# One scatter-addition per expert tile, with waits read from a table made on the chip

**Trace summary.** One profiled execution on the slowest core, in us unless ns is written; L12 is line 12 of the kernel. 1 busy time (PEld: TensorE's weight loads), 2 busy tenths in 40 slices (PEclk: granted clock), 3 DMA queues, 4 the chain that ended last, 5 costly groups with the idle time before them and its releaser, 6 DMA issues.

```text
span 1440.0 us, 35206 instructions
## 1 busy us (share of the span) xinstructions
PE 1316.5 (91%) x8422; PEld 1144.4 (79%) x8423; DVE 1091.5 (76%) x4421; ACT 817.4 (57%) x3092; POOL 779.1 (54%) x719
## 2 busy tenths in 40 slices
PE   7999999999868999999978899999998489999994
PEld 3678999999763788888868798888887469988883
DVE  0468999999993577766647699999999867677663
ACT  0338777777751466655534677777787334444441
POOL 1311344444552488888875124443445638888887
PEclk9999999999985899999999999999999789999998
DMA  5201222223443277777771012212244347777776
GB/s 148 66 6 37 68 75 76 75 68 123 144 143 110 47 110 107 108 107 105 107 133 19 22 50 75 75 58 74 75 148 133 118 72 108 106 110 107 106 105 73
DMA packets 119358, 129.51 MB, mean 90 GB/s; under 512 B 14033, under 2 KB 110289, under 8 KB 119249
## 3 DMA queue, kind: packets, MB, share of 16 engines
q0 software_dynamic: 47040, 54.55, 25.8%
q1 hardware_dynamic: 72208, 73.68, 16.7%
HBM read 61.00 MB, written 67.17 MB: 89 GB/s over the span
## 4 chain that ended last, share of the span: by engine, by line
PE 27%; DVE 27%; issue 18%; POOL 16%; DMA 9%; ACT 2%; POOLq 1%; SPq 0%; DVEq 0%; ACTq 0%
POOL x_between L1374 7%; POOL out L1374 7%; DVE EX L974 6%; DMA out<-yt,spot 4%; DVE nmx L930 3%; DMA x_between<-yt,spot 3%; PE SC L503 3%; DVE PTl L920 3%; PE SC L543 2%; PE YB L551 2%; PE SC L551 2%; PE SC L552 2%; PE SC L553 2%; DVE xn L1026 2%; PE YB L553 2%
## 5 line engine op out<-in xcount | busy, mean ns | idle before, releaser
L784 ACT ACTIVATE EX<-SC,nmx 128x77 f32<-128x77 f32 x1024 | 319.4, 346 | 51.7 <-DVE nmx L930 51.6
L1374 POOL DMA_INDIRECT out<-yt,spot x142 | 220.4, 1552 | 64.0 <-issue 37.6
L1374 POOL DMA_INDIRECT x_between<-yt,spot x142 | 221.1, 1557 | 48.7 <-issue 38.7
L784 ACT ACTIVATION_READ_ACCUMULATOR EX<-SC,nmx 128x1 f32 x1024 | 233.2, 228 | 0.0
L551 PE MATMUL YB<-VW,PTh 128*128 128x256 f32 x640 | 202.2, 316 | 4.0 <-DVE PTl L920 2.1
L1344 POOL TENSOR_TENSOR rstd<-vre,neghalf 128x1 f32<-128x1 f32 x64 | 35.1, 549 | 289.2 <-DVE vre L1074 289.2
L552 PE MATMUL YB<-VW,PTh 128*128 128x256 f32 x640 | 186.1, 291 | 0.0
L553 PE MATMUL YB<-VW,PTl 128*128 128x256 f32 x640 | 186.0, 291 | 0.0
L1352 POOL DMA_INDIRECT expert_rows_in<-xn,slot x128 | 139.7, 1091 | 65.5 <-DVE xn L1084 36.5
L1237 DVE SCALAR_TENSOR_TENSOR spot<-far,tok,spare 128x1 uint32<-128x1 f32 x284 | 60.1, 218 | 122.8 <-DMA x_between<-yt,spot 63.9
L772 ACT ACTIVATE PTh<-PT 128x512 fp32r<-128x512 f32 (+1 forms) x192 | 102.8, 545 | 87.5 <-PE PT L567 87.5
(11 more groups left out here) (220 smaller groups left out, 3799.7 us busy)
## 6 DMA issues: line engine op xcount, KB each, us to landing
xgt<-expert_rows_in SPq DMA_DIRECT2D x142, 132.0 KB
Wraw<-in_up SPq DMA_DIRECT2D x16, 512.0 KB, 4.6
Wraw<-in_dn SPq DMA_DIRECT2D x16, 512.0 KB, 5.6
xin<-in_x SPq DMA_DIRECT2D x32, 128.0 KB, 2.1
xr<-in_x SPq DMA_DIRECT2D x32, 128.0 KB, 2.5
x_between<-x SPq DMA_DIRECT2D x32, 128.0 KB, 2.4
xin<-x_between SPq DMA_DIRECT2D x32, 128.0 KB, 2.0
xr<-x_between SPq DMA_DIRECT2D x32, 128.0 KB, 2.5
```

Of the source, the lines that this page charges most:

```text
L784: m = f(EX[:, q, h * NKEY:(h + 1) * NKEY], SC[g][:, k:k + NKEY], ACT.Exp, bias=nmx[:, q, h:h + 1], accum_out=esum[:, q, h:h + 1])
L1374: g.indirect_dma_start(out=x, out_offset=bass.IndirectOffsetOnAxis(ap=spot[:, k, t.slot(4), :], axis=0), in_=yt[:, t.slot(4), :], in_offse ...
```

**Old kernel.**

| | before |
|---|---|
| median of 3 runs | 1443.46 us (1441.16 to 1443.55) |
| the profiled execution: its time, its span | 1441.84 us, 1440.0 us |
| TensorE busy | 1316.5 us, 91% |
| VectorE busy | 1091.5 us, 76% |
| ScalarE busy | 817.4 us, 57% |
| GpSimd busy | 779.1 us, 54% |
| GpSimd indirect additions (L1374) | 284, 441.5 us busy |
| packets of the software DMA queue | 47040, 54.55 MB |

**Reference program.**

```python
# top-2 of 8 experts per token; combine weight is 0 for the other six
combine = zeros((T, E)).at[arange(T)[:, None], top_idx].add(weights)
h = act(einsum('td,edf->etf', xt, w1))      # relu squared in layer 0, gelu in layer 1; f = 512
y = einsum('etf,efd->etd', h, w2)
x = x + tanh(g_ffn) * einsum('te,etd->td', combine, y)
```

**Modification.** Each tile makes one indirect addition of its 128 rows, whichever of its tokens' results they are. GpSimd waits before the addition of a tile for that of two tiles back, and for that of the preceding tile against a number from a table, `tadd`: for a tile whose expert is the preceding tile's, the number of additions that are already due before that one; for a tile that begins another expert, 16 more, so that the preceding tile's addition must have landed. VectorE makes `tadd` in the table phase, from counts that GpSimd writes ahead of it. The comparison of experts that chose between the two additions (`top_e`, `far`) is gone, and there are 4 x 128 spare rows in place of 8 x 128.

```diff
-SPARE = 2 * 4 * P
+SPARE = 4 * P
-        TAB = 26
-        META = 8
+        TAB = 28
+        META = 5
 # VectorE, table phase
+                after(25)
+                v.tensor_tensor(turned[:, 1:MT], texpP[0:1, 1:MT], texpP[0:1, 0:MT - 1], ALU.is_gt).then_inc(tab_d, 1)
+                after(27)
+                dve.wait_ge(m_by, 4 * (l + 1))
+                v.scalar_tensor_tensor(out=tadd[:, 1:MT], in0=turned[:, 1:MT], scalar=16.0, in1=added_by[:, 0:MT - 1],
+                                       op0=ALU.mult, op1=ALU.add).then_inc(tab_d, 1)
 # VectorE, per tile
-                        v.tensor_tensor(top_e[:, o, :], meta[:, M_E:M_E + 1], meta[:, M_E + 1:M_E + 2],
-                                        ALU.max).then_inc(m_meta, 1)
...
-                        v.tensor_scalar(far[:, o, 0:1], top_e[:, o, :], texpP[:, row], NOWHERE,
-                                        ALU.is_equal, ALU.mult).then_inc(m_meta, 1)
-                        v.tensor_scalar(far[:, o, 1:2], top_e[:, o, :], texpP[:, row], NOWHERE,
-                                        ALU.is_gt, ALU.mult).then_inc(m_meta, 1)
-                        after(4)
...
-                        for k, added in enumerate((m_one, m_two)):
-                            wait(dve, added[o], u.at(-4).dmas(4, l * ring(o)))
-                            v.scalar_tensor_tensor(out=spot[:, k, o, :], in0=far[:, o, k:k + 1], scalar=tok[:, o, :],
-                                                   in1=spare[:, 4 * k + o:4 * k + o + 1], op0=ALU.add,
-                                                   op1=ALU.min).then_inc(m_spot, 1)
+                        wait(dve, m_add[o], u.at(-4).dmas(4, l * ring(o)))
+                        v.tensor_tensor(spot[:, o, :], tok[:, o, :], spare[:, o:o + 1], ALU.min).then_inc(m_spot, 1)
...
-                        dve.wait_ge(m_spot, u.done(M0 * 2, 2))
-                        for added in (m_one, m_two):
-                            wait(dve, added[o], u.at(-4).dmas(4, l * ring(o)))
+                        wait(dve, m_add[o], u.at(-4).dmas(4, l * ring(o)))
 # GpSimd, ahead of the table phase
+                for c in range(4):
+                    g.iota(added_by[:].rearrange("p (n c) -> p n c", c=4)[:, :, c], pattern=[[16, (MT + 1) // 4]],
+                           base=16 * ring(c) * l, channel_multiplier=0,
+                           allow_small_or_imprecise_dtypes=True).then_inc(m_by, 1)
 # GpSimd, per tile
+                most = 16 * ring(0) * LAYERS
+                pool.wait_ge(tab_d, TAB * (l + 1))
 
                 def experts(j):
-                    t = j.at(-3)
-                    if t.exists(MT):
-                        if t.at(-1).exists(MT):
-                            gate(pool, "pool", m_one[t.at(-1).slot(4)], t.at(-1).dmas(4, l * ring(t.at(-1).slot(4))))
-                        add(t, 1, m_two)
                     t = j.at(-2)
                     if t.exists(MT):
+                        for k in (2, 1):
+                            r = t.at(-k)
+                            if not r.exists(MT):
+                                continue
+                            if k == 1 and (not isinstance(t.i, int) or t.c > 4):
+                                need = pool.value_load(tadd[0:1, bass.ds(t.number(), 1)], min_val=16, max_val=most)
+                                pool.wait_ge(m_add[r.slot(4)], need)
+                                pool.sem_inc(passed["pool"], 1)
+                            else:
+                                gate(pool, "pool", m_add[r.slot(4)], r.dmas(4, l * ring(r.slot(4))))
+                        gate(pool, "pool", m_spot, t.done(M0))
                         gate(pool, "pool", m_y, t.done(M0))
-                        add(t, 0, m_one)
-
-                expert_steps(pool, experts, 0, MT + 3)
+                        g.indirect_dma_start(
+                            out=x, out_offset=bass.IndirectOffsetOnAxis(ap=spot[:, t.slot(4), :], axis=0),
+                            in_=yt[:, t.slot(4), :], in_offset=None, compute_op=ALU.add).then_inc(m_add[t.slot(4)], 16)
+
+                expert_steps(pool, experts, 0, MT + 2)
```

More of the change, by code:

```diff
@@ L122, in build @@
         tval = sb("tval", [P, 3])
-        diag = sb("diag", [P, 3, MT])
         texpP = sb("texpP", [P, MT])
@@ L158, in build @@
         whi_d, wlo_v, wlo_p = sem("w_hi"), sem("w_lo_dve"), sem("w_lo_pool")
-        m_ld, m_one, m_two = ([sem(f"{n}{k}") for k in range(4)] for n in
-                              ("rows_loaded", "first_results_added", "second_results_added"))
+        m_ld, m_add = ([sem(f"{n}{k}") for k in range(4)] for n in ("rows_loaded", "results_added"))
         m_t, m_xhi, m_xlo, m_meta = sem("rows_turned"), sem("rows_hi"), sem("rows_lo"), sem("rows_meta")
@@ L163, in build @@
                                                                 "hidden_hi", "hidden_lo"))
-        m_dn, m_y, m_spot = sem("down"), sem("result"), sem("result_places")
+        m_dn, m_y, m_spot, m_by = sem("down"), sem("result"), sem("result_places"), sem("additions_counted")
         pad_set = sem("probs_pad_set")
@@ L253, in build @@
         wrow = sb("wrow", [P, 4, 1], F32, moe)
-        top_e = sb("top_e", [P, 4, 1], F32, moe)
-        far = sb("far", [P, 4, 2], F32, moe)
         tok = sb("tok", [P, 4, 1], F32, moe)
-        spot = sb("spot", [P, 2, 4, 1], U32, moe)
+        spot = sb("spot", [P, 4, 1], U32, moe)
+        sb("ahead_d", [P, 96], F32, moe)
+        diag = sb("diag", [P, 3, MT], F32, moe)
+        turned = sb("turned", [1, MT], F32, moe)
+        added_by = sb("added_by", [1, MT + 1], F32, moe)
+        tadd = sb("tadd", [1, MT], I32, moe)
         moe.close()
@@ L413, in _ @@
                     for k in range(4):
-                        sp.wait_ge(m_one[k], 16 * ring(k) * l)
-                        sp.wait_ge(m_two[k], 16 * ring(k) * l)
+                        sp.wait_ge(m_add[k], 16 * ring(k) * l)
                 T0, R0 = l * NT, l * NT // 2
@@ L479, in _ @@
             for k in range(4):
-                sp.wait_ge(m_one[k], 16 * ring(k) * LAYERS)
-                sp.wait_ge(m_two[k], 16 * ring(k) * LAYERS)
+                sp.wait_ge(m_add[k], 16 * ring(k) * LAYERS)
         @block.tensor
@@ L1309, in _ @@
                     for k in range(4):
-                        pool.wait_ge(m_one[k], 16 * ring(k))
-                        pool.wait_ge(m_two[k], 16 * ring(k))
+                        pool.wait_ge(m_add[k], 16 * ring(k))
                 for i in (KV - 2, KV - 1):
```

**Outcome.** Faster: a run takes 2.8% less time than it did.

The changed kernel took 1402.30 us (median of 4 runs, 1401.17 to 1407.18) against 1443.51 us (4 runs of before, 1441.16 to 1445.47): ratio 0.9716, 95% interval 0.9697 to 0.9734, 41 us less. The profiled execution took 1407.18 us, the longest of the four; its span is 1405.4 us, so the two traces differ by 34.6 us.

What follows compares the result with a forecast made beforehand. Before, GpSimd's two DMA issues per tile set the pace at 3.71 us; after, TensorE at 3.47. Layer 1's 20 us and layer 0's 14, against 1 and 3 given back, make 30 us less: 1413 us, range 1403 to 1428.

Steps and rivals of the forecast that it cites:

- GpSimd sets the pace before, at 3.71 us a tile, and TensorE after, at 3.47: Expert stages: two 1.85 us GpSimd issues per tile bound the kernel; removing one leaves TensorE the limit at 3.47 us.
- Layer 1 gains 20 us: Layer 1's expert stage: last result ready at about 1414.3 us, landed at 1419.8 in place of 1440.
- Layer 0 gains 14 us: End of layer 0: last result at about 735 us, where TensorE starts the next layer's keys, not at 749.3.
- 4 us to be given back: Set against the gains: 1 us for the longer table phase, 3 us for lag from expert changes and last tiles' latency.
- The wait two tiles back allows 2.74 us a tile: GpSimd's remaining wait: 1.55 + 0.30 + 3.63 us from issue to landing for two tiles, still under TensorE's 3.47 a tile.
- The full 5.5 us at a change of expert: At most seven expert changes wait 5.5 us for the landing; four result buffers should absorb most of that.
- The strongest way to slower: GpSimd's table load and wait cost 2.5 us a tile behind the landing: 4.0 us a tile, near 1483 us; slower 0.06.

**Why the prediction missed, point by point.**

The prediction was 1413 us, range 1403 to 1428; the time was 1402.3, below the range by 0.7 us. The direction and the mechanism held, the size was too small: 30 us forecast, 41 measured. When the same kernel ran again on another occasion it gained 38 (1407.45 against 1445.36), which lies inside the range, so the last 0.7 us are within what occasions differ by; the step that failed, below, did so in every trace.

The main cause of the gain is GpSimd's issue time. Two indirect additions per tile held GpSimd for 3.71 us; with one, it needs 1.85, and TensorE, at 3.42 us a tile in layer 1, sets the pace. It is shown from both sides: with four small operations added to GpSimd per tile and no traffic the kernel took 1479 us, its additions 4.05 us apart; with 256 KB of extra writes per tile by another queue, and the DMA share back at 0.70, it took 1410.0 and kept the gain (ratio 0.9749, the changed kernel beside it 0.9741).

- *GpSimd sets the pace before, at 3.71 us a tile, and TensorE after, at 3.47.* Held: TensorE's waits are 0.2 us in all from 500 to 720 us, and its pace in layer 1 was 3.42 us. That it is the limit is shown too: with a third of its up product left out the kernel took 1366 us, each tile 0.28 us faster of the 0.47 that were taken out.
- *Layer 1 gains 20 us.* Its stage, from first addition to end, became 22.0 us shorter (268.60 to 246.56). From the first to the last addition it took 239.6 us where the forecast had 242.9, and the end after the last issue cost 6.9 us and not 5.5.
- *Layer 0 gains 14 us*, as TensorE starts the next layer when the last result is ready. Measured: 14.3 from the first addition on, with TensorE's start at 737.31 us and VectorE's last result at 737.48.
- *4 us to be given back, 1 for the longer table phase and 3 for lag at changes of expert and the last tiles.* This is the step that failed: nothing was given back. The two stages kept 14.3 + 22.0 = 36.3 us, and 36.3 and 37.0 in a second trace of the same kernel and in one where an unused tile restores the old layout of the on-chip memory. The two new table operations take 0.4 us of VectorE (459.24 to 459.63), and the way from table phase to first addition became no longer: 43.9 us, and 45.5 in the second trace, against 46.0. That it became shorter is not the change's doing as far as the rows go: TensorE's granted clock over this way, part of it at 1.2 GHz, was 0.63, 0.61 and 0.61. In layer 1 the changes of expert left no lag; in GpSimd's timeline of the changed kernel one is seen as a gap and made good at once.

```profile
1248.71 1.55 POOL L1389 DMA_INDIRECT out<-yt,spot  x1 [1.91 <-DMA out<-yt,spot]
1253.65 1.55 POOL L1389 DMA_INDIRECT out<-yt,spot  x1 [3.39 <-DVE spot L1234]
1255.56 1.55 POOL L1389 DMA_INDIRECT out<-yt,spot  x1 [0.37 <-issue]
1259.53 1.55 POOL L1389 DMA_INDIRECT out<-yt,spot  x1 [2.42 <-DMA out<-yt,spot]
1262.50 1.55 POOL L1389 DMA_INDIRECT out<-yt,spot  x1 [1.42 <-DVE yt L1241]
1265.93 1.55 POOL L1389 DMA_INDIRECT out<-yt,spot  x1 [1.88 <-DMA out<-yt,spot]
```

  4.94 us where the preceding addition is waited for, then 1.91: five tiles in 17.22 us, 3.44 each. GpSimd's spare time pays, and TensorE has no gap. The first five tiles wait in full as well, which the prediction left out; their additions are 4.35 to 5.42 us apart, and TensorE again waits 0.2 us at most. Lag there was at the end of layer 0, where the last addition was issued at 744.29 us, 6 us after its result was done (737.96), but TensorE had gone on without it, and the way from there to layer 1's first addition took 421.5 us against 422.1 before.
- *The wait two tiles back allows 2.74 us a tile.* About right for a wrong reason. The sum set the issue of 1.55 us ahead of the landing of 3.63, but that row begins when the issue does (it starts 1.86 us after the issue ahead of it); left out was the time from the landing to the next issue. In the changed kernel's chain of waits:

```profile
1393.18 3.79 DMA out<-yt,spot
1396.97 0.03 issue
1396.99 0.38 POOLq L1382
```

  the landing is 3.79 us after the issue's start, the next addition but one starts at 1398.47, 1.5 us later: 5.29 us for two tiles, 2.65 each. The full 5.5 us at a change of expert has the same error; the one shown above cost 4.94. Under a faster TensorE, with a third of the up product left out, it was 2.90.
- *The strongest way to slower, 2.5 us a tile for the table's entry.* No row gave the 2.5, and it did not come: wait, load and second wait together took 1.5 us after the landing, within GpSimd's spare time. But the neighbouring danger is real: with the wait at every tile and no table the kernel took 1587 us, 4.80 us a tile.

Put together without the attention, the trace shows 14.3 + 22.0 + 2.1 + 0.5 = 38.9 us where 30 were forecast. Against that stands the attention of layer 0, which the change does not touch and which ended 4.4 us later in the traced execution. Neither the second trace nor the old layout brought the earlier time back, and over all the kernels with this attention code the end of it spread by 5.7 us. By the first attention tile, at 98 us, 1.9 of the 4.4 us are there, and 1.4 of them are in one row of TensorE, 20 matmuls after an idle time of 3.04 us; before the change, after it, and with the old layout:

```profile
73.08 4.58 PE L543 MATMUL SC<-wo_sb,VTZ 128*128 128x256 f32 x20 [3.04 <-DVE A L897]
73.54 5.99 PE L542 MATMUL SC<-wo_sb,VTZ 128*128 128x256 f32 x20 [3.04 <-DVE A L896]
73.36 7.63 PE L543 MATMUL SC<-wo_sb,VTZ 128*128 128x256 f32 x20 [3.05 <-DVE A L897]
```

The granted clock from 75 to 80 us was 1.00 (2.4 GHz), 0.86 and 0.54 (part at 1.2 GHz) in these three. Why the same work after the same idle time got another clock is open, and so is the rest of the 4.4 us.

The traced execution, at 1407.2 us, so gained the 34.6 us of the account; the three at 1401.2 to 1403.2 have no trace. Their granted clock over the whole execution was 0.959 to 0.961, the traced one's 0.958. Of the twelve executions of this kernel, of its repetition and with the old layout, those at 0.959 or more took 1398.5 to 1403.2 us and the others, at 0.956 to 0.958, 1403.7 to 1410.3; that the clock is the cause is not shown.

On the order of the additions, the Trainium skill ("DMA: Bandwidth & Descriptors", Rules for kernel authors) says that an accumulating DMA reads its destination and writes it later, so that another write that lands in between is lost, and asks for a wait on the earlier DMA's semaphore. No run here shows a lost addition; every kernel keeps the waits at changes of expert.

**What to carry to other kernels.**

When an issuing engine repeats one instruction at a constant spacing and its idle rows say "issue", count instructions per tile on it before bytes: one less is worth its whole spacing until the next engine's pace is met. Read that next pace where the buffers still hide the first limit (here early in the stage), and size the gain by it, not by the busy time removed (221 us here, for 41). If fewer transfers need stricter order, make the order depend on data: a full wait at a few tiles is paid from spare time, at all of them it cost 185 us more than the table version.

**What the runs showed of the hardware.**

An indirect addition of 128 rows of 1 KB held GpSimd for 1.55 us and spaced issues 1.85 us apart, with one or with two per tile and at a DMA share of 0.74 as at 0.48. Its landing came 3.6 to 3.8 us after the start of the issue in the stages, and 6.7 us after it at the change of layer (731.70 to 738.42), while the core's DMA moved 218 GB/s. The Trainium skill ("DMA: Bandwidth & Descriptors", Anatomy of one DMA) calls descriptor generation small and puts the fixed cost at completion; for this form the trace differs, since the issue alone was 1.55 of 3.7 us and, being GpSimd's own time, was what set the pace before.

While GpSimd built keys in `KTZ` at the start of layer 0's expert stage (4.48 us), VectorE operations that take 0.15 to 0.22 us elsewhere were recorded with 1.94 and 2.16 us before the change (`mine`, `top_e`) and with 1.95 and 1.56 us after it (`mine`, `wsec`).
